# An audio tower on one core: the selection's key lows, its chunk order and the written-out mixes

## The chip, the core and the metric

The kernel runs on one core of a Trainium2 chip. A core has five engines with an instruction queue each: TensorE (PE in the rows; PEld is its weight load) multiplies, VectorE (DVE) and ScalarE (ACT) work element by element, GpSimd (POOL) does so too and issues indirect transfers, SyncE (SP) issues transfers. All of them work from the core's SBUF; products of TensorE land in PSUM. The metric is device microseconds (us) from the first to the last instruction and what lies around them; three runs of the kernel before give 2438.22 in the median (2437.72 to 2438.75).

## The reference

The input `x` is 8 batches of 4096 tokens of 128 numbers. The stages, in the order in which they run:

```python
scores = einsum('bsd,d->bs', x, W[0]) + b[0]        # selection: the 16 best of each block of 128
h = the selected tokens                             # 8 x 512 tokens
h = h + retention(layernorm(h))                     # 4 heads, decayed sums
h = h + mix1(layernorm(h))                          # 8 experts, the best 1 per token
k = video_embeds @ Wk.T + bk                        # cross attention: 128 videos of 64 frames
v = video_embeds @ Wv.T + bv
h = h + cross(layernorm(h), k, v)                   # softmax within each video, mean over videos
h = h + mix2(layernorm(h))                          # 8 experts, the best 2 per token, layer norm of each
```

Keys and values of the cross attention don't depend on the tokens. The kernel computes them during the selection, while `x` streams in.

## The kernel before

Each stage is a block of code with one function per engine; engines wait for each other by counting semaphores alone, each runs its own list in order, and a stage ends when all five have ended. No scheduler moves anything: the order on each engine is the order of the code.

**The selection** (`select_and_project`). Two streams run side by side, in 16 steps called chunks.

The tokens: `x` lies as 256 blocks of 128 tokens, 128 blocks to a half. A chunk is 16 tokens of each of a half's 128 blocks, 1 MB; chunks 0 to 7 are the first half. SyncE loads chunk c + 4 when chunk c is reduced (L312). The product of a chunk with the weights is done by VectorE for every fourth chunk (L372) and by GpSimd for the others (L348), into one of three places; VectorE sums each token's 128 products (`tensor_reduce`, L375). GpSimd may write its place again when the chunk that last used it is reduced. After chunk 7, and again after chunk 15, VectorE chooses the 16 best of each block (`choose`, L391 to L400); SyncE writes the row numbers out (L322) and reads them back turned (L251), and GpSimd gathers the chosen rows (L257), two after each of its later products and the rest behind the last. The gathers of the second half belong to the next stage.

The embeddings: a chunk is 512 frames of video embeddings. ScalarE loads them four chunks ahead (L422). TensorE turns them (four transposes, L481), ScalarE copies the turned chunk to SBUF (L443), TensorE makes the keys of two heads (L487; each head's weights stand twice, so that both halves of the 128 partitions hold the same 64 numbers) and the values (L490). Keys are kept as two parts: ScalarE adds the bias and rounds (L449, the high part, on all 128 partitions), and VectorE writes on the upper 64 partitions what rounding lost (L383, the low part). VectorE adds the values' bias (L386). Values have two places in PSUM, keys one per head, so TensorE's key products of the next chunk wait for the lows.

On VectorE a chunk is therefore: its product if it is a fourth one, the reduce, the lows of both heads, the values' copy, and then the next chunk.

Weights: at its start ScalarE issues the loads of the key and value weights, four chunks of embeddings and nine late loads (query and output weights and the query bias, L426 to L433), which are needed at the stage's end.

**The mixes of experts** (`route_and_mix`, called with 1 and with 2). Tokens are sorted by expert into tiles of 128 rows, each expert's last tile padded; 4096 rows make up to 40 tiles here and 8192 up to 72 (`SLOT_TILES`). For each tile GpSimd gathers its rows (L1377) and scatters the finished tile (L1384), SyncE loads the expert's first weights, TensorE turns the rows and makes both products, ScalarE applies bias and relu, VectorE adds the second bias and, in the second mix, normalizes. Eight tiles are in flight. GpSimd's code is written out tile by tile; that of the other four engines is a loop of eight tiles per turn with the first and last turn written out, and its tile counts sit in registers.

Of the kernel before, what the change touches and what calls it, by code (L numbers as in the profile page):

```python
# [15 lines left out]
F32 = mybir.dt.float32  # L16
# [7 lines left out]
ds = bass.ds  # L24
# [236 lines left out]
def select_and_project(nc, a, K):  # L261

    with ExitStack() as ctx:
# [23 lines left out]
        psK = ps("psK", [P, H1, KC])  # L287
# [8 lines left out]
        key_highs, key_lows, values_done = sem("key_highs"), sem("key_lows"), sem("values_done")  # L296
        rows_chosen = sem("rows_chosen")
# [6 lines left out]
        with nc.Block() as block:  # L304
            @block.sync
            def _(sp):
# [19 lines left out]
                for c in range(4, HALF + 4):  # L326
                    load_next(c)
# [31 lines left out]
            def _(dve):  # L359
# [3 lines left out]
                dve.nop().then_inc(key_lows, H1)  # L363
                dve.nop().then_inc(values_done, 2)
                dve.wait_ge(consts_in, 48)
                steps.mark(dve.tensor_copy(K.ident_r[:], ident))
                def chunk(it, f, s):
# [18 lines left out]
                        dve.tensor_tensor(K.values[:, :, ds(c * SUB, SUB), :].rearrange("p h t e -> p t h e"),  # L386
                                          psV[:, s % 2, :].rearrange("p (t h e) -> p t h e", t=SUB, h=H1),
# [14 lines left out]
                for f in range(2):  # L402
                    with dve.Fori(0, TURNS // 2) as half:
                        steps.turn(half, 1)
                        for s in range(4):
                            chunk(half + f * (TURNS // 2), f, s)
                    steps.end(TURNS // 2)
                    choose(f)
                dve.wait_ge(qo_in, 16 * (5 + 2 * H1))
# [3 lines left out]
            def _(act):  # L413
# [12 lines left out]
                act.dma_start(wraw[:, 0, :], a["L1_attn_Wq"]).then_inc(qo_in, 16)  # L426
                for side in range(2):
                    for copy in range(2):
                        act.dma_start(wraw[:, 3 + side, copy * DH1:(copy + 1) * DH1],
                                      a["L1_attn_Wo"][:, side * DH1:(side + 1) * DH1]).then_inc(qo_in, 16)  # L430
                for h in range(H1):
# [9 lines left out]
                def chunk(c, s, ahead):  # L441
                    act.wait_ge(embT_ready, c + 1)
                    act.activation(embT[:, s % 2, :], psT[:, s % 2, :], ACT.Copy).then_inc(embT_copied, 1)  # L443
                    if ahead:

                        load(c + 4, s)
# [1611 lines left out]
```

## Time and profile before

| | us |
|---|---|
| median of three runs | 2438.22 |
| profiled execution | 2437.9 |
| its span, first to last instruction | 2436.0 |
| selection, to the next stage's first transfer | 0 to 131 |
| first mix, with the gathers that open it | 419 to 532 |
| cross attention and its surroundings | 532 to 2214 |
| second mix | 2214 to 2413 |

A row of the order in time has its start, its duration, the engine and line, what it writes and reads, how many like it were merged, and in brackets how long the engine had been idle before it and what ended that. ACTq and SPq are the issuing of transfers by those engines; an issue can be long because it must wait. A grouped row has the count, the busy time, the mean of one in ns, and the idle time before the group with what ended it.

### The profile page before, as it was taken

The numbers are of one execution on the slowest core, as the hardware profiler recorded it, in microseconds if no ns is written. First come the engines' busy times: TensorE is split into PE (matmuls) and PEld (weight loads), VectorE is DVE, ScalarE is ACT, GpSimd is POOL, SyncE is SP. The second block draws the span as 40 slices with busy tenths as digits, with TensorE's granted clock in tenths as the row PEclk, the third lists the DMA queues.
The fourth block names the chain that finished last, engine by engine and source line by source line (L and its number), as shares of the span: only waits on it lengthen the run. The fifth ranks groups of instructions, "written<-read, shape, count | busy, mean of one in ns | idle before, by whom it ended". The sixth has DMA issues, their size and how long they took to land. (4 is left out here: it accounts for less than half of the span.)

```text
span 2436.0 us, 49640 instructions
## 1 busy us (share of the span) xinstructions
PE 2101.1 (86%) x12135; PEld 1447.6 (59%) x12136; DVE 2015.8 (83%) x3447; ACT 1887.1 (77%) x6240; POOL 1591.6 (65%) x1721
## 2 busy tenths in 40 slices
PE   4651495958999999999999999999999999968993
PEld 2330375845666666666666666666666666568883
DVE  5958884127999999999999999999999999845664
ACT  2353454647999999999999999999999999847772
POOL 4667313754777776777777777677777677636773
PEclk9875795988999999999999999999999999967997
DMA  6410003540000000000000000000000000043555
GB/s 219 153 32 0 1 1 101 166 107 1 0 1 1 0 1 0 0 0 0 0 0 0 0 0 0 1 0 0 1 0 0 0 0 0 0 94 112 156 155 151
DMA packets 80013, 88.69 MB, mean 36 GB/s; under 512 B 22832, under 2 KB 56752, under 8 KB 77872
## 3 DMA queue, kind: packets, MB, share of 16 engines
q1 hardware_dynamic: 61248, 66.12, 9.2%
q0 software_dynamic: 8192, 16.87, 2.4%
q10 hardware_dynamic: 10480, 4.73, 0.7%
q14 instruction: 67, 0.55, 0.1%
q8 instruction: 26, 0.43, 0.1%
HBM read 74.01 MB, written 13.68 MB: 36 GB/s over the span
## 5 line engine op out<-in xcount | busy, mean ns | idle before, releaser
L1951 POOL TENSOR_TENSOR attend_weights<-attend_weights,attend_scales 128x512 f32<-128x512 f32 x1024 | 1046.8, 1043 | 448.7 <-DVE attend_scales L1863 448.7
L1840 DVE TENSOR_REDUCE attend_maxima<-attend_psL 128x16 fp32r<-128x1024 f32 x512 | 621.1, 1213 | 7.8 <-PE attend_psL L1762 7.7
L1911 ACT ACTIVATE attend_turned<-attend_psT 128x512 f32<-128x512 f32 x1024 | 551.8, 593 | 7.1 <-PE attend_psT L1781 4.3
L1857 DVE TENSOR_REDUCE attend_sums<-attend_weights 128x12 f32<-128x768 f32 (+1 forms) x512 | 550.9, 1076 | 3.8 <-ACT attend_weights L1894 3.6
L1781 PE MATMUL attend_psT<-consts,attend_weights 128*128 128x128 f32 x4096 | 533.3, 273 | 2.7 <-POOL attend_weights L1951 0.9
L1781 PEld LDWEIGHTS attend_psT<-consts,attend_weights 128*128 128x128 f32 x4096 | 476.2, 140 | 56.1 <-POOL attend_weights L1951 7.7
L1794 PE MATMUL attend_psA<-attend_turned,attend_chunk_values 128*64 128x512 f32 x2048 | 495.9, 605 | 0.8 <-ACT attend_turned L1911 0.8
L1761 PE MATMUL attend_psL<-keys,attend_q_high 128*128 (+1 forms) x1024 | 467.4, 456 | 13.4 <-ACT attend_weights L1905 11.5
L1762 PE MATMUL attend_psL<-keys,attend_q_low 128*128 (+1 forms) x1024 | 407.4, 398 | 0.0
L1897 ACT ACTIVATE attend_weights<-attend_weights 128x512 f32<-128x512 f32 x512 | 325.1, 635 | 83.0 <-DVE attend_weights L1850 72.6
L1850 DVE TENSOR_TENSOR attend_weights<-attend_psL,attend_maxima 128x512 f32<-128x512 f32 x512 | 338.3, 661 | 31.1 <-issue 0.2
L1761 PEld LDWEIGHTS attend_psL<-keys,attend_q_high 128*128 128x128 f32 x1024 | 192.5, 188 | 288.4 <-issue 201.8
L1903 ACT ACTIVATE attend_weights<-attend_psL,attend_maxima 128x64 f32<-128x64 f32 x1024 | 308.9, 317 | 10.6 <-DVE attend_maxima L1840 10.6
L1905 ACT ACTIVATE attend_weights<-attend_psL,attend_maxima 128x64 f32<-128x64 f32 x1024 | 241.9, 342 | 0.0
L1794 PEld LDWEIGHTS attend_psA<-attend_turned,attend_chunk_values 128*64 128x64 f32 x2048 | 124.0, 136 | 190.2 <-issue 190.2
L1903 ACT ACTIVATION_READ_ACCUMULATOR attend_weights<-attend_psL,attend_maxima 128x1 f32 x1024 | 211.5, 207 | 0.0
L1762 PEld LDWEIGHTS attend_psL<-keys,attend_q_low 128*128 128x128 f32 x1024 | 194.8, 190 | 18.0 <-issue 3.6
L1894 ACT ACTIVATE attend_weights<-attend_psL 128x512 f32<-128x512 f32 x256 | 149.4, 584 | 0.5 <-PE attend_psL L1771 0.5
L1467 ACT ACTIVATE moe2mix_hidT<-moe2mix_psH,moe_b 128x128 f32<-128x128 f32 x288 | 82.3, 368 | 43.8 <-PE moe2mix_psH L1411 43.8
L1954 POOL COPY attend_chunk_values<-values 128x256 f32 (+1 forms) x256 | 101.7, 397 | 0.0
L1771 PE MATMUL attend_psL<-attend_maxima,ident_r 128*128 128x512 f32 x256 | 97.6, 381 | 0.8 <-DVE attend_maxima L1840 0.8
L1863 DVE RECIPROCAL attend_scales<-attend_sums 128x32 f32<-128x32 f32 x256 | 90.4, 353 | 8.9
(332 smaller groups left out, 2676.1 us busy)
## 6 DMA issues: line engine op xcount, KB each, us to landing
moe2mix_w_tile<-in_L_ffn_w_dram SPq DMA_DIRECT2D x72, 256.0 KB
select_xbuf<-in_x_dram SPq DMA_DIRECT2D x16, 1024.0 KB, 4.8
moe1mix_w_tile<-in_L_ffn_W_dram SPq DMA_DIRECT2D x40, 256.0 KB
select_emb<-L_attn_video_embeds_dram ACTq DMA_DIRECT2D x16, 256.0 KB, 4.4
moe2back_back<-result SPq DMA_DIRECT2D x8, 512.0 KB, 7.2
normed<-moe2route_normed SPq DMA_DIRECT2D x4, 520.0 KB, 8.5
normed<-moe1route_normed SPq DMA_DIRECT2D x4, 512.0 KB, 4.3
crossnorm_back<-result SPq DMA_DIRECT2D x8, 256.0 KB, 5.8
```

The lines of the kernel that those rows point to most:

```text
L1761: pe.matmul(psL[:, j, :], q_high[h][:, tile], K.keys[:, ds(key, KC)], start=True, stop=False, skip_group_check=True)
L1762: pe.matmul(psL[:, j, :], q_low[h][:, tile], K.keys[:, ds(key, KC)], start=False, stop=(SHIFTED_BY[j] != "TensorE"), skip_group_check=True ...
L1781: mm = pe.matmul(psT[:, j % 2, k * P:(k + 1) * P], weights[:, 4 * parity + j, k * P:(k + 1) * P], ident, is_transpose=True, start=(k == 0) ...
L1794: mm = pe.matmul(psA[part, :], chunk_values[:, parity, k, :], turned[:, parity, k, :], start=(first and k < 2), stop=(k >= SUB - 2), skip_ ...
L1840: dve.tensor_reduce(maxima[:, both, :].rearrange("p j v -> p (j v)"), psL[:, both, :].rearrange("p j (v f) -> p (j v) f", f=FR), X, ALU.ma ...
L1850: dve.tensor_tensor(videos(weights[:, 4 * parity + j, :]), videos(psL[:, j, :]), maxima[:, j, :, None].bitcast(F32).to_broadcast([P, VC, F ...
L1857: dve.tensor_reduce(sums[:].rearrange("p j v -> p (j v)")[:, left], weights[:].rearrange("p j (v f) -> p (j v) f", f=FR)[:, left], X, ALU. ...
L1897: act.activation(into, into, ACT.Exp).then_inc(exped, 1)
L1903: ins = act.activation(into[:, video], psL[:, j, video], ACT.Exp, bias=shift, accum_out=sums[:, 4 * parity + j, v:v + 1])
L1905: ins = act.activation(into[:, video], psL[:, j, video], ACT.Exp, bias=shift)
L1911: act.activation(turned[:, parity, :, j * P:(j + 1) * P], psT[:, j % 2, :].rearrange("p (k q) -> p k q", k=SUB), ACT.Copy).then_inc(turned ...
L1951: pool.tensor_tensor(w, w, scales[:, s, :, None].to_broadcast([P, VC, FR]), ALU.mult).then_inc(normalised, 1)
```

## The change

In the selection:

- The lows move from VectorE to TensorE and ScalarE. The key products stay open in PSUM; TensorE multiplies the rounded highs by a negative identity (`minus_r`, new, written by VectorE at the start) onto them (`take_high`), which leaves the rest that rounding lost without its bias, and ScalarE adds the bias and writes the upper half (`low`).
- The keys get two places in PSUM per head instead of one.
- TensorE turns the embeddings of chunk c + 1 ahead of the products of chunk c, and ScalarE copies them ahead too.
- VectorE copies the values of chunk c - 2 after the reduce of chunk c (`keep_values`).
- The nine late loads move from ScalarE's queue to SyncE's, between the loads of chunks 5 and 6 of `x`.
- The loops of the selection are written out.

In both mixes the loops are written out, and the number of tiles is `full`, the most that the padding can need: 39 and 71. GpSimd's code, already written out, changes in that number alone.

```diff
-        psK = ps("psK", [P, H1, KC])
+        psK = ps("psK", [P, 2, H1, KC])
+        minus_r = sb("minus_r", [P, P], F32R)
...
# SyncE
-                for c in range(4, HALF + 4):
+                load_next(4)
+                load_next(5)
+                sp.dma_start(wraw[:, 0, :], a["L1_attn_Wq"]).then_inc(qo_in, 16)
...
+                for c in range(6, HALF + 4):
                     load_next(c)
# VectorE
+                dve.tensor_scalar(minus_r[:], ident, -1.0, None, ALU.mult).then_inc(minus_set, 1)
...
-                        for h in range(H1):
-
-                            dve.wait_ge(key_highs, c * H1 + h + 1)
-                            cols = ds(c * KC + h * KEYS, KC)
-                            dve.scalar_tensor_tensor(K.keys[64:P, cols], psK[64:P, h, :], bk2[64:P, h:h + 1],
-                                                     K.keys[64:P, cols].bitcast(F32), ALU.add, ALU.subtract).then_inc(key_lows, 1)
+                def keep_values(c):
                         dve.wait_ge(values_ready, c + 1)
...
                 for f in range(2):
...
+                            chunk(it, f, s)
+                            if it * 4 + s >= 2:
+                                keep_values(it * 4 + s - 2)
                     choose(f)
+                keep_values(CHUNKS - 2)
+                keep_values(CHUNKS - 1)
# ScalarE
+                def low(c):
+                    for h in range(H1):
+                        act.wait_ge(highs_taken, c * H1 + h + 1)
+                        act.activation(K.keys[64:P, c * KC + h * KEYS:c * KC + h * KEYS + KC], psK[64:P, c % 2, h, :], ACT.Identity,
+                                       bias=bk2[64:P, h:h + 1]).then_inc(key_lows, 1)
...
+                turned(0)
+                for c in range(CHUNKS):
+                    if c + 1 < CHUNKS:
+                        turned(c + 1)
+                    if c > 0:
+                        low(c - 1)
                     for h in range(H1):
                         act.wait_ge(keys_ready, c * H1 + h + 1)
...
# TensorE
+                def take_high(c):
+
+                    for h in range(H1):
+                        pe.wait_ge(key_highs, c * H1 + h + 1)
+                        pe.matmul(psK[:, c % 2, h, :], minus_r[:], K.keys[:, c * KC + h * KEYS:c * KC + h * KEYS + KC],
+                                  start=False, stop=True, skip_group_check=True).then_inc(highs_taken, 1)
...
+                turn_rows(0)
+                for c in range(CHUNKS):
+                    if c + 1 < CHUNKS:
+                        turn_rows(c + 1)
+                    if c > 0:
+                        take_high(c - 1)
+                    pe.wait_ge(embT_copied, c + 1)
+
+                    pe.wait_ge(key_lows, (c + 1) * H1)
...
# the mixes
-            turns = tiles // RING
-            MARKS = 3 if last else 0
+            full = (top * N + E * (P - 1)) // P
+            assert full <= tiles
...
-                    for t in range(tiles + BEHIND):
-                        if t + RING < tiles:
+                    for t in range(full + BEHIND):
+                        if t + RING < full:
```

How it moves the instructions is seen at three places. First VectorE in the selection, before: one chunk that GpSimd has multiplied, from its reduce to its values. Names in brackets are the semaphores waited for; REGISTER_ALU rows count the loop.

```order
L375 ISA [waits select_pool_products]
L375 TENSOR_REDUCE select_scores<-select_prod 128x16
L381 ISA
L383 ISA [waits select_key_highs]
L383 SCALAR_TENSOR_TENSOR keys<-select_psK,select_bk,keys 64x512
L381 REGISTER_ALU
L383 ISA [waits select_key_highs]
L383 SCALAR_TENSOR_TENSOR keys<-select_psK,select_bk,keys 64x512
L385 REGISTER_ALU
L386 ISA [waits select_values_ready]
L386 TENSOR_TENSOR values<-select_psV,select_bv_all 128x4x2x64
```

The same engine in the changed kernel, from its product of chunk 0 to its product of chunk 4 and the copy behind it.

```order
L384 TENSOR_TENSOR select_prod<-select_xbuf,select_wtok 128x2048 [waits select_x_in0]
L387 TENSOR_REDUCE select_scores<-select_prod 128x16 [waits select_select_steps]
L387 TENSOR_REDUCE select_scores<-select_prod 128x16 [waits select_pool_products,select_chunks_reduced]
L387 TENSOR_REDUCE select_scores<-select_prod 128x16 [waits select_pool_products]
L393 TENSOR_TENSOR values<-select_psV,select_bv_all 128x4x2x64 [waits select_values_ready]
L387 TENSOR_REDUCE select_scores<-select_prod 128x16 [waits select_pool_products]
L393 TENSOR_TENSOR values<-select_psV,select_bv_all 128x4x2x64 [waits select_values_ready]
L384 TENSOR_TENSOR select_prod<-select_xbuf,select_wtok 128x2048 [waits select_x_in0]
L387 TENSOR_REDUCE select_scores<-select_prod 128x16 [waits select_select_steps]
L393 TENSOR_TENSOR values<-select_psV,select_bv_all 128x4x2x64 [waits select_values_ready,select_chunks_reduced]
```

The two lows and their waits for highs are gone from each chunk, and three reduces stand ahead of the first copy of values.

Second ScalarE at the start, before: from the embeddings' loads to the first turned chunk.

```order
L422 DMA select_emb<-in_L_attn_video_embeds_dram 128x4x128 x4
L426 DMA select_wraw<-in_L_attn_Wq_dram 128x128
L429 DMA select_wraw<-in_L_attn_Wo_dram 128x64 x4
L433 DMA bq<-in_L_attn_bq_dram 64x1 x4
L437 ACT_TABLE_LOAD
L437 ACTIVATE select_wk<-select_psT 128x64 x4
L439 ACTIVATE select_wvT<-select_psT 128x128
```

The changed kernel, from the same loads to the highs of chunk 1 (L454 copies a turned chunk, L467 writes highs, L445 lows).

```order
L431 DMA select_emb<-in_L_attn_video_embeds_dram 128x4x128 x4
L438 ACT_TABLE_LOAD
L438 ACTIVATE select_wk<-select_psT 128x64 x4
L440 ACTIVATE select_wvT<-select_psT 128x128
L454 ACTIVATE select_embT<-select_psT 128x512
L431 DMA select_emb<-in_L_attn_video_embeds_dram 128x4x128
L454 ACTIVATE select_embT<-select_psT 128x512
L431 DMA select_emb<-in_L_attn_video_embeds_dram 128x4x128
L467 ACTIVATE keys<-select_psK,select_bk 128x512 x2
L454 ACTIVATE select_embT<-select_psT 128x512
L431 DMA select_emb<-in_L_attn_video_embeds_dram 128x4x128
L445 ACTIVATE keys<-select_psK,select_bk 64x512 x2
```

The nine late loads have left the place between the embeddings' loads and the table load, and two chunks are copied ahead of the first highs.

Third TensorE, before: one chunk of the loop and the transposes of the next.

```order
L481 MATMUL select_psT<-consts,select_emb 128x128 x4
L483 REGISTER_ALU
L485 REGISTER_ALU
L487 MATMUL select_psK<-select_embT,select_wk 128x512 x2
L490 MATMUL select_psV<-select_wvT,select_embT 128x128 x4
```

The changed kernel: the transposes of chunks 0 and 1, then chunk 0 and chunk 1.

```order
L503 MATMUL select_psT<-consts,select_emb 128x128 x8
L516 MATMUL select_psK<-select_embT,select_wk 128x512 x2
L519 MATMUL select_psV<-select_wvT,select_embT 128x128 x4
L503 MATMUL select_psT<-consts,select_emb 128x128 x4
L493 MATMUL select_psK<-keys,select_minus_r 128x512 x2
L516 MATMUL select_psK<-select_embT,select_wk 128x512 x2
L519 MATMUL select_psV<-select_wvT,select_embT 128x128 x4
```

The transposes stand a chunk ahead, and from chunk 1 on two matmuls that subtract the highs of the chunk before stand ahead of the key products.

## Rows read from the trace of the kernel before

**Rows 1.** Busy time by stretch, selection: us, each engine (instructions), PEclk, DMA share, GB/s.
```profile
0.00:131.00 131.00, 65.07 (x261) 40.66 (x262) 93.06 (x91) 34.51 (x61) 73.70 (x32) 0.89 0.52 176
```

**Rows 2.** Grouped lines of the selection: xcount | busy us, mean ns | idle before.
```profile
L375 DVE TENSOR_REDUCE select_scores<-select_prod 128x2048 f32 x16 | 36.5, 2279 | 2.0 <-POOL select_prod L348 1.1 <-DVE select_prod L372 0.8
L383 DVE SCALAR_TENSOR_TENSOR keys<-select_psK,select_bk,keys 64x512 f32 x32 | 23.4, 756 | 21.5 <-ACT keys L449 20.2 <-DVE select_scores L375 0.8
L449 ACT ACTIVATE keys<-select_psK,select_bk 128x512 f32 (+1 forms) x32 | 22.0, 687 | 53.0 <-PE select_psK L487 53.0
...
L386 DVE TENSOR_TENSOR values<-select_psV,select_bv_all 128x512 f32 x16 | 11.1, 692 | 0.8 <-PE select_psV L490 0.2
...
L443 ACT ACTIVATE select_embT<-select_psT 128x512 f32<-128x512 f32 x16 | 9.6, 597 | 13.1 <-PE select_psT L481 13.1
```

**Rows 3.** The tile of products: duration ns min/median/max, first and last start.
```profile
L348 POOL TENSOR_TENSOR select_prod<-select_xbuf,select_wtok x12: 4497/4524/6556, 12.8 to 114.2; 128x2048 f32<-128x2048 f32 x12
L372 DVE TENSOR_TENSOR select_prod<-select_xbuf,select_wtok x4: 2279/3506/4720, 9.9 to 100.4; 128x2048 f32<-128x2048 f32 x4
```

**Rows 4.** Order in time, all engines, start of the selection.
```profile
12.80 8.96 POOL L348 TENSOR_TENSOR select_prod<-select_xbuf,select_wtok 128x2048 f32<-128x2048 f32 x2 [12.37 <-DMA select_xbuf<-in_x_dram]
15.26 3.38 ACTq L426 DMA_DIRECT2D select_wraw<-in_L_attn_Wq_dram  x1
...
20.61 2.69 ACTq L433 DMA_DIRECT2D bq<-in_L_attn_bq_dram  x4
23.33 1.28 ACT L437 ACT_TABLE_LOAD   x1 [23.20 <-issue]
...
25.61 1.11 PE L481 MATMUL select_psT<-consts,select_emb 128*128 128x128 f32 x4 [8.98 <-ACT select_wvT L439]
...
27.49 3.77 PE L487 MATMUL select_psK<-select_embT,select_wk 128*128 128x512 f32 x4 [0.77 <-ACT select_embT L443]
...
30.56 0.76 DVE L383 SCALAR_TENSOR_TENSOR keys<-select_psK,select_bk,keys 64x512 f32 x1 [15.88 <-ACT keys L449]
31.06 1.91 PE L490 MATMUL select_psV<-select_wvT,select_embT 128*128 128x128 f32 x8
```

**Rows 5.** Order in time, VectorE and GpSimd around chunks 5 and 7.
```profile
45.39 11.03 POOL L348 TENSOR_TENSOR select_prod<-select_xbuf,select_wtok 128x2048 f32<-128x2048 f32 x2 [4.71 <-DVE select_scores L375]
...
66.76 2.27 DVE L375 TENSOR_REDUCE select_scores<-select_prod 128x2048 f32 x1
...
69.18 8.98 POOL L348 TENSOR_TENSOR select_prod<-select_xbuf,select_wtok 128x2048 f32<-128x2048 f32 x2 [5.40 <-DVE select_scores L375]
```

**Rows 6.** Order in time, GpSimd's first and last gather of the selection.
```profile
88.94 1.14 POOL L257 DMA_INDIRECT hidden<-in_x_dram,rowidx  x1 [10.78 <-DMA rowidx<-chosen_rows]
...
127.70 0.94 POOL L257 DMA_INDIRECT hidden<-in_x_dram,rowidx  x1 [0.30 <-issue]
```

**Rows 7.** Tiles of x, then of embeddings: a load from issue to landing.
```profile
DMA to landing us min/median/max: 4.5/4.8/14.3
...
DMA to landing us min/median/max: 2.6/4.4/16.4
```

**Rows 8.** First mix: order in time of GpSimd, then the grouped line of gathers.
```profile
470.14 0.97 POOL L1377 DMA_INDIRECT moe1mix_rows<-normed,moe_source  x1 [0.30 <-issue]
471.41 0.99 POOL L1384 DMA_INDIRECT result<-moe1mix_result,moe_target  x1 [0.30 <-issue]
...
L1377 POOL DMA_INDIRECT moe1mix_rows<-normed,moe_source x40 | 38.6, 966 | 18.7 <-issue 11.3 <-POOLq L1113 4.5 <-DVE moe1mix_result L1520 2.9
```

**Rows 9.** Busy time by stretch as in rows 1: retention, first routing, second mix.
```profile
340.00:360.00 20.00, 19.81 (x132) 15.82 (x132) 17.91 (x73) 11.31 (x42) 3.78 (x7) 1.00 0.01 2
...
380.00:400.00 20.00, 16.79 (x84) 16.43 (x84) 6.37 (x34) 10.13 (x24) 3.02 (x3) 0.50 0.52 125
...
2280.00:2320.00 40.00, 36.98 (x297) 34.43 (x298) 24.86 (x123) 28.06 (x109) 30.55 (x32) 1.00 0.53 156
```

**Rows 10.** Grouped line of cross attention: a matmul with the rounded identity.
```profile
L1771 PE MATMUL attend_psL<-attend_maxima,ident_r 128*128 128x512 f32 x256 | 97.6, 381 | 0.8 <-DVE attend_maxima L1840 0.8
```

More of the change, by code:

```diff
@@ L402, in _ @@
                 for f in range(2):
-                    with dve.Fori(0, TURNS // 2) as half:
-                        steps.turn(half, 1)
+                    for it in range(f * (TURNS // 2), (f + 1) * (TURNS // 2)):
                         for s in range(4):
-                            chunk(half + f * (TURNS // 2), f, s)
-                    steps.end(TURNS // 2)
+                            chunk(it, f, s)
+                            if it * 4 + s >= 2:
+                                keep_values(it * 4 + s - 2)
                     choose(f)
+                keep_values(CHUNKS - 2)
+                keep_values(CHUNKS - 1)
                 dve.wait_ge(qo_in, 16 * (5 + 2 * H1))
@@ L425, in _ @@
                     load(s, s)
[L426 to L431, printed above, removed]
-                    for part in (slice(0, 64), slice(64, P)):
-                        act.dma_start(K.bq2[part, h:h + 1], column(a["L1_attn_bq"][h * DH1:(h + 1) * DH1])).then_inc(qo_in, 16)
                 act.wait_ge(weightT_ready, 2)
@@ L1361, in load @@
                         sp.dma_start(w1_tile[:, s % W1S, :], w1_of[:, ds(e, 1), :].rearrange("d a f -> d (a f)")).then_inc(w1_in[s % W1S], 16)
-                    for s in range(W1S):
-                        load(s, s)
-                    with sp.Fori(0, turns - 1) as it:
-                        for s in range(RING):
-                            sp.wait_ge(hid_ready, it * RING + (s + 1))
-                            load(it * RING + (s + W1S), s)
-                    for s in range(RING - W1S):
-                        sp.wait_ge(hid_ready, tiles - RING + s + 1)
-                        load(tiles - RING + s + W1S, s)
+                    for t in range(full):
+                        if t >= W1S:
+                            sp.wait_ge(hid_ready, t - W1S + 1)
+                        load(t, t)
                 @block.gpsimd
@@ L1413, in first_product, with second_product @@
                         mm.then_inc(hid_ready, 1)
[L1415 removed]
+                    def second_product(t):
+                        s, [e] = t, experts(pe, t, 1)
                         pe.wait_ge(hidT_done, t + 1)
[L1417 removed]
+                        if t >= 2:
                             pe.wait_ge(mixed_used if last else result_ready, t - 1)
@@ L1547, in _ @@
                     dve.wait_ge(weights_in, weights_landed)
-                    e = experts(dve, 0, RING)
-                    for s in range(RING):
-                        begin(s, s, e[s], None)
-                        if s > 0:
-                            finish(s - 1, s - 1, e[s - 1], s == 1)
-                    with dve.Fori(1, turns) as it:
-                        steps.turn(it - 1, RING * MARKS)
-                        for s in range(RING):
-                            t = it * RING + s
-                            if s == 0:
-                                before, own = experts(dve, t - 1, 2)
-                            else:
-                                before, [own] = own, experts(dve, t, 1)
-                            begin(t, s, own, it)
-                            finish(t - 1, (s - 1) % RING, before)
-                    steps.end(turns - 1)
-                    finish(tiles - 1, RING - 1, experts(dve, tiles - 1, 1)[0])
+                    own = None
+                    for t in range(full):
+                        earlier, [own] = own, experts(dve, t, 1)
+                        begin(t, own)
+                        if t > 0:
+                            finish(t - 1, earlier)
+                    finish(full - 1, own)
         if not last:
```

147 lines of the change are left out of this document (68 added, 79 removed).

## The prediction

> **What bounds the kernel now.** I read the stretches by stage first, then the grouped lines of the selection, then its order in time, then the two mixes. The change touches the selection (0 to 131 us) and the two mixes of experts; cross attention, the largest stage, is only pushed along. In the selection no engine is full: VectorE is busy 93.06 us of 131, GpSimd 73.70, TensorE 65.07, ScalarE 34.51 [rows 1]. So waits decide, and the order in time shows three different ones.
>
> At the start ScalarE issues the nine late weight loads from 15.26 to 23.30 us, then loads its table, and only then can the first embeddings be turned, at 25.61. VectorE, which must correct the key lows of chunk 0 before it may reduce chunk 1, waits 15.88 us for them although GpSimd had the products of chunks 1 and 2 ready at 21.76 [rows 4]. From there to 69.03, the end of chunk 7's reduce [rows 5], VectorE is nearly full: reduces of 2.28 us, two lows of 0.76 and a values copy of 0.69 in each chunk [rows 2]. After the first choice GpSimd is the late one: its first gather begins at 88.94 and the last of sixteen, with five products among them, ends at 128.64 [rows 6]; the stage ends with that.
>
> In the mixes GpSimd has one gather and one scatter per tile, 0.97 and 0.99 us with 0.30 of issue ahead of each, 2.56 us in all, back to back; over the forty tiles of the first mix its gathers wait 2.9 us in all for results [rows 8].
>
> I count against the profiled execution, 2437.9 us for a span of 2436.0; the median of the runs is 2438.22, 0.3 above it.
>
> **The start of the selection.** Without the nine issues ScalarE's table load (1.28 us) can begin at 15.26 and end near 16.55. Before, TensorE turned embeddings 1.0 us after that load's end; the weights it needs came through TensorE at 15.96 to 16.62, so the copies end near 17.7. The other condition is the embeddings. They were issued from 5.07 us on and an embeddings load lands 2.6 to 16.4 us after its issue [rows 7], 21.5 at the worst. I take 18.2, near the lower end, as before the first transpose waited for the weights' copies and not for embeddings [rows 4].
>
> From there TensorE at the durations of its first chunk [rows 4]: two chunks' transposes, 2 x 1.11, to 20.4; the key products of chunk 0 (27.49 to 31.06, 3.57) to 24.0; its values products, 1.91, to 25.9. VectorE meanwhile reduces chunk 1 behind GpSimd's product (17.3) and chunk 2 (21.8), to 24.2, then waits for those values: copy 26.1 to 26.75, reduce of chunk 3 to 29.2. GpSimd's product 3 (21.8 to 26.3) is not late, as its place is free when chunk 1 is reduced. The product of chunk 5, which waits for reduce 3, began at 45.39 [rows 5]; now it can at 29.35.
>
> **Chunks 4 to 7.** VectorE's own product (chunk 4) takes 2.28 us alone and up to 4.72 where a GpSimd product runs; GpSimd's take 4.52, and up to 6.56 there [rows 3]. The two do not share: one waits for the other. So product 5 runs 29.35 to 33.9, VectorE's product 33.9 to 36.2, reduce 4 to 38.6, values to 39.3, reduce 5 to 41.65; GpSimd's product 6 ends at 40.5, product 7 (its place is free after reduce 5) runs 41.8 to 46.3, and reduce 7 ends at 48.7. Before that was 69.03, so 20.3 us are gained: 16 of them by chunk 3, the rest because the lows are off VectorE.
>
> What hides the added work: per chunk TensorE now has 0.60 of transposes, two matmuls that subtract the highs, 1.98 of key products and 1.05 of values (the full-speed durations). The subtracting matmul has no row; the nearest is the 128x512 matmul with the rounded identity in cross attention, 0.38 us [rows 10]; at most it is a key product's two passes, 0.86, and for nothing it can't be had. I take 0.38: 4.4 us per chunk (bound 5.35). ScalarE has 0.60 + 2 x 0.69 + two lows at 0.69 (a low has half the partitions and the same columns) = 3.36 [rows 2], plus waits, under 4.4. With values two behind, TensorE's values of chunk 4 must end before 44.6 and do at about 44; those of chunk 5 have until the first choice. If the matmuls cost the upper bound, chunk 4's values come 2 to 3 us late and the gain is 2.5 less.
>
> **From chunk 7 to the end of the stage nothing is gained.** GpSimd goes straight from reduce 7 to products 9 and 10 (8.98 us at 69.18 [rows 5]), the choice, the rows' way through memory, and from 88.94 on gathers and products without a gap of note. The sixteen lows that leave VectorE there (16 x 0.76 = 12 us) are off the path: 59.6 us from 69.03 to 128.64, before and after. ScalarE's and TensorE's tail (last lows, query and output weights) ends, by the same durations, some 2 us ahead of the last gather. So the stage is 20.3 us shorter.
>
> **The mixes.** Written out, they run 39 and 71 tiles where the loops, bound to turns of eight, ran 40 and 72. Each dropped tile is a gather and a scatter, 2.56 us, on the engine that sets the pace: 5.1 us. The register work that goes from the other engines is hidden by GpSimd's pace.
>
> The Trainium skill, Runtime: NRT & Kernel Launch, section Instruction fetch mechanics, says that a taken branch out of the fetched window stalls while straight code streams behind execution. By that rule leaving the loops would give more than the one tile. The row speaks against: five turns of the loops cost GpSimd no more than those 2.9 us [rows 8], so a stall of another engine there is hidden, and the sum stays.
>
> Sum: 2437.9 - 20.3 - 5.1 = 2412.5 us.
>
> **Rivals.**
> (1) The late weights, now in SyncE's queue, hold back x. They stand between the loads of chunks 5 and 6. If they take the 8.04 us they took on ScalarE, from 20.2, chunk 6 is issued at 28.2 instead of 24.2. An x load lands 4.5 to 14.3 us after its issue, 4.8 in the median [rows 7]: 33.0 is in time for product 6 at 36.2, 42.5 is 6.3 too late, and with the products behind it 5.3 us of the gain go: 2417.8. For it speaks that the same nine were slow to issue while x was in flight [rows 4]; against, that the worst landing belongs to the first loads, four deep. A rule of the Trainium skill bears on the same place: DMA: Bandwidth & Descriptors, section Queues, rings and completion order, has each DMA engine take turns between queues by packets, which would slow the small embeddings beside a denser x. By it the embeddings would land late; even 16.4 us fits their lead of four chunks of 4.4, so the sum stays.
> (2) VectorE is the pace to the end: then the second half gives another 12 us, 2401. Against it rows 6, where GpSimd has no gap to give.
> (3) TensorE's clock falls otherwise in the stages behind. At the higher level (granted 1.00) TensorE is 99% busy, 19.81 of 20 us, at 340 us; at 380 us it is 16.79 busy at 0.50 [rows 9]. A stage that begins 20 us earlier may see its level change at another point: 5 us more or less at the lower level in the first stretch costs or gives half of it; the second at full clock gives up to 8. So 2404 to 2417.
> (4) Slower: the written-out mixes run short of instructions. Place: TensorE, 110 tiles; it is 36.98 us busy in 40 [rows 9], 2.37 of 2.56 per tile, so 0.19 us of slack. Each microsecond of stall per tile beyond that costs 110 us. The point from which it decides: 25.4 / 110 + 0.19 = 0.42 us per tile; at 0.7 it is 2412.5 + 110 x 0.51 = 2469. Against it: the stretch at 340 us is code without a loop too, at 99% busy.
> (5) That the change doesn't do what it says: embeddings or x feed too slowly for the earlier start, TensorE's start falls at 21.5, values at 29.3, and 3 to 12 of the 20.3 us are lost: 2416 to 2424.
>
> **Chances.** Forecast, 2409 to 2416 (start between 17.7 and 18.8, matmul between its bounds): 0.64. Rival 1: 0.08. Rival 2: 0.03. Rival 3: 0.11, half each way. Rival 4: 0.04. Rival 5: 0.10. The range of 2404 to 2421 leaves out rival 4, rival 2 and part of 5 and 3. Within 0.2% (4.9 us) is what a measurement of this kernel can't tell from no change; faster than that is every case but rival 4 and the far end of 5: faster 0.94, same 0.02, slower 0.04.
>
> **What would show it.** Right: ScalarE's table load near 15.3; first embeddings turned near 18.2; VectorE's first wait for values below 3 us; reduce 7 ending near 48.7; first gather near 68.6 and last near 108.3; GpSimd still at 2.56 us per tile, with 39 and 71 gathers. Wrong: a wait of GpSimd for x (rival 1), a first gather that moves while the last moves further (rival 2), TensorE idle on embeddings or matmuls at half speed behind 30 us (rival 5), GpSimd waiting for results in mid-mix (rival 4).

## The result, and the profile after

The changed kernel takes 2401.79 us (median of 6 runs, 2397.09 to 2403.23) where the kernel before takes 2437.59 (6 runs, 2433.74 to 2438.75): a ratio of 0.9852, 95% interval 0.9839 to 0.9865. That is 36 us faster; forecast were 25.7, and the time lies 2.2 us below the low end of the range. The profiled execution has a span of 2399.3 us, 36.7 less than before. Set side by side, the starts and ends of the stages in the two traces say where these came from:

| up to | before | after | ahead | gained here | forecast here |
|---|---|---|---|---|---|
| end of the last gather of the selection | 128.64 | 108.83 | 19.8 | 19.8 | 20.3 |
| first update of the rows in retention | 286.0 | 267.6 | 18.4 | -1.4 | 0 |
| first gather of the first mix | 419.2 | 401.1 | 18.1 | -0.3 | 0 |
| last scatter of the first mix | 522.7 | 502.1 | 20.6 | 2.5 | 2.56 |
| first key product of cross attention | 562.1 | 541.4 | 20.7 | 0.1 | 0 |
| last key product of cross attention | 2115.2 | 2084.0 | 31.2 | 10.5 | 0 |
| first gather of the second mix | 2214.3 | 2182.6 | 31.7 | 0.5 | 0 |
| last scatter of the second mix | 2406.5 | 2370.0 | 36.5 | 4.8 | 2.56 |
| end | 2436.0 | 2399.3 | 36.7 | 0.2 | 0 |

The selection and the first mix went as forecast. The miss is cross attention, a stage whose code the change does not touch, and to a smaller part the second mix.

**The selection.** Order in time of the changed kernel, the steps that answer to [rows 4 to 6] (start, length, engine, line, in brackets the wait ahead):

```profile
15.29 1.28 ACT L438 ACT_TABLE_LOAD   x1 [15.29 <-issue]
...
18.84 1.09 PE L503 MATMUL select_psT<-consts,select_emb 128*128 128x128 f32 x4 [2.15 <-DMA select_emb<-L_attn_video_embeds_dram]
...
19.96 0.60 ACT L454 ACTIVATE select_embT<-select_psT 128x512 f32<-128x512 f32 x1 [2.50 <-PE select_psT L503]
...
22.12 1.11 PE L503 MATMUL select_psT<-consts,select_emb 128*128 128x128 f32 x4 [2.19 <-DMA select_emb<-L_attn_video_embeds_dram]
...
27.40 0.69 DVE L393 TENSOR_TENSOR values<-select_psV,select_bv_all 128x512 f32<-128x512 f32 x1 [3.41 <-PE select_psV L519]
28.01 2.27 DVE L387 TENSOR_REDUCE select_scores<-select_prod 128x16 f32<-128x2048 f32 x1
...
47.09 2.29 DVE L387 TENSOR_REDUCE select_scores<-select_prod 128x16 f32<-128x2048 f32 x1 [1.33 <-POOL select_prod L360]
...
69.25 1.14 POOL L257 DMA_INDIRECT hidden<-in_x_dram,rowidx  x1 [10.73 <-DMA rowidx<-chosen_rows]
...
107.89 0.94 POOL L257 DMA_INDIRECT hidden<-in_x_dram,rowidx  x1 [0.30 <-issue]
```

VectorE's first wait behind the reduces fell from 15.88 us to 3.41. Chunk 7's reduce ends at 49.38 (before: 69.03), and from there to the last gather's end the stage takes 59.5 us, as it did (59.6). The lows have moved: in the grouped lines of the selection they are a group of ScalarE and one of TensorE, and VectorE has none.

```profile
L467 ACT ACTIVATE keys<-select_psK,select_bk 128x512 fp32r<-128x512 f32 x32 | 20.6, 684 | 3.7 <-PE select_psK L516 3.3
L445 ACT ACTIVATE keys<-select_psK,select_bk 64x512 fp32r<-64x512 f32 x32 | 20.1, 676 | 1.2 <-PE select_psK L493 0.7
...
L493 PE MATMUL select_psK<-keys,select_minus_r 128*128 128x512 f32 x32 | 12.4, 469 | 0.0
```

**Retention** took 1.4 us longer, and the rise of TensorE's clock accounts for it. Its matmuls begin at 273.8 before and at 254.0 after. The busy time by stretch of the two kernels (columns as in [rows 1]; the granted clock is the third number from the end), the kernel before first:

```profile
260.00:280.00 20.00, 5.87 (x18) 3.62 (x18) 14.02 (x18) 7.66 (x17) 4.26 (x3) 0.53 0.00 0
```

```profile
260.00:280.00 20.00, 19.71 (x123) 14.99 (x122) 15.84 (x64) 11.46 (x44) 3.26 (x6) 0.96 0.00 1
```

A mean of 0.53 between the levels 0.50 and 1.00 puts the rise at 278.8, one of 0.96 at 261.6: 5.0 us behind the first matmul before, 7.6 after. That is 2.6 us more of busy TensorE at half speed, worth 1.3 by this estimate. It is not tied to the change: over the fourteen kernels listed below the rise comes 4.8 to 8.0 us behind the first matmul and the first update of the rows 12.1 to 13.7 us behind it, later where the rise is later, with the old selection as with the new.

**Cross attention.** Waits of ScalarE and TensorE in this stage, kernel before (us in total, times, longest):

```profile
ACT attend_weights L1897 <- issue: 10.2, 6, 1.8
...
ACT attend_turned L1911 <- issue: 2.7, 6, 0.6
...
PE attend_psL L1761 <- ACT attend_weights L1905: 11.5, 8, 2.0
```

The same TensorE wait in the changed kernel, whose ScalarE has no wait for "issue" there at all:

```profile
PE attend_psL L1759 <- ACT attend_weights L1903: 3.7, 2, 1.9
```

"Issue" means that ScalarE waited for nothing that the profile shows. Six times says where: ScalarE's outer loop runs seven turns, and the six stand one turn (about 195 us) apart, each just behind the branch back. Order in time of ScalarE, kernel before, at one of them:

```profile
948.12 1.07 ACT L1911 ACTIVATE attend_turned<-attend_psT 128x512 f32<-128x512 f32 x2
951.00 0.63 ACT L1897 ACTIVATE attend_weights<-attend_weights 128x512 f32<-128x512 f32 x1 [1.82 <-issue]
```

And between 900 and 2050 us, where every engine runs loops and no new code, the DMA queues of the kernel before show this (packets, MB, share):

```profile
q14 instruction: 30, 0.25, 0.1%
```

In the changed kernel:

```profile
DMA packets 0, 0.00 MB, mean 0 GB/s; under 512 B 0, under 2 KB 0, under 8 KB 0
```

Thirty packets of 8 KB are five a turn in six turns. In the turn above three of the five move within 5 us of the branch back, the first at 949.1, as ScalarE's wait begins. Instructions already run are fetched again in each turn. A rule of the Trainium skill stands behind this row (Runtime: NRT & Kernel Launch, section Instruction fetch mechanics): a taken branch whose target has left the fetched window stalls until it is fetched. The trace agrees: the wait of 1.82 us stands behind a branch that is taken, with a packet in it.

**The mixes.** GpSimd's gather and scatter in mid-mix, and its grouped line, answer to [rows 8]: same pace, 39 gathers, the same 2.7 us of waiting for results.

```profile
464.96 0.96 POOL L1402 DMA_INDIRECT moe1mix_rows<-normed,moe_source  x1 [0.30 <-issue]
466.23 0.99 POOL L1409 DMA_INDIRECT result<-moe1mix_result,moe_target  x1 [0.30 <-DVE moe1mix_result L1527]
...
L1402 POOL DMA_INDIRECT moe1mix_rows<-normed,moe_source x39 | 37.7, 967 | 18.5 <-issue 11.3 <-POOLq L1143 4.5 <-DVE moe1mix_result L1527 2.7
```

The second mix differs at its end, where no gathers are left and VectorE sets the pace. Its first operation of the last tiles, kernel before, comes every 2.15 us:

```profile
2397.88 0.29 DVE L1523 TENSOR_TENSOR moe2mix_result<-moe2mix_psY,moe_b 128x128 f32<-128x128 f32 x1 [0.35 <-PE moe2mix_psY L1426]
2400.03 0.29 DVE L1523 TENSOR_TENSOR moe2mix_result<-moe2mix_psY,moe_b 128x128 f32<-128x128 f32 x1 [0.36 <-PE moe2mix_psY L1426]
```

and every 1.94 in the changed kernel:

```profile
2363.32 0.29 DVE L1530 TENSOR_TENSOR moe2mix_result<-moe2mix_psY,moe_b 128x128 f32<-128x128 f32 x1 [0.20 <-issue]
2365.26 0.29 DVE L1530 TENSOR_TENSOR moe2mix_result<-moe2mix_psY,moe_b 128x128 f32<-128x128 f32 x1
```

From the last gather's start to the last scatter's start 19.0 us became 16.9. How much of this the loops explain is seen in the experiment on the tiles.

### The profile page after: what moved, and what is told of

Its sections match the earlier page's. It is cut to its first block and busy times, and to the rows that moved or that the text cites. A ratio compares the mean times of both kernels' runs of the same rounds, so it can differ in the third digit from the quotient of the medians.

```text
span 2399.3 us, 48330 instructions
## 1 busy us (share of the span) xinstructions
PE 2095.0 (87%) x12131; PEld 1449.3 (60%) x12131; DVE 1987.5 (83%) x3406; ACT 1899.5 (79%) x6259; POOL 1588.3 (66%) x1717
## 5 line engine op out<-in xcount | busy, mean ns | idle before, releaser
L1792 PEld LDWEIGHTS attend_psA<-attend_turned,attend_chunk_values 128*64 128x64 f32 x2048 | 124.3, 136 | 190.1 <-issue 190.1
```

Source lines behind the costliest of these rows:

```text
L1792: mm = pe.matmul(psA[part, :], chunk_values[:, parity, k, :], turned[:, parity, k, :], start=(first and k < 2), stop=(k >= SUB - 2), skip_ ...
```

## The experiments

Times are medians, ratios are to the kernel before on the same chip, with 95% intervals. Where a loop "begins" is the number of ScalarE instructions ahead of it in the compiled program. "Packets" are those of instructions between 900 and 2050 us.

**Does the place of ScalarE's loop make cross attention slow?** Four kernels move that loop and nothing else, by instructions that only add to an unused semaphore, put on ScalarE ahead of the stage (here with one, in the changed kernel; the others have 80 and 16 in the kernel before, and 80 in the changed one):

```
                     act.nop().then_inc(normT_copied, 2)
+                    for _ in range(1):
+                        act.nop().then_inc(pad, 1)
```

One instruction in the changed kernel:

> One instruction that only adds to an unused semaphore is put on ScalarE ahead of cross attention; nothing else differs from the changed kernel. Code-place theory: a turn of ScalarE's outer loop in cross attention is 329 instructions of 64 bytes; instructions come in pieces of 8 KB, 128 instructions, and a turn that touches four pieces fetches them again in each of its later turns while one that touches three does not. With the start of the loop 23 instructions behind a border in the compiled program of the changed kernel and 24 in the one before, the border that fits both traces is the one where 24 is one too many; so one instruction brings back six stalls of ScalarE (1.8 and 0.5 us each) and about 10.5 us, to 2412, with five instruction packets of 8 KB a turn between 900 and 2050 us. Rival, TensorE's clock or the earlier start of the stage gave the 10.5 us: no change, 2402.

2399.05 us, ratio 0.9843 [0.9827, 0.9860], no packets. My form of the theory fell: the loop begins at 1432 here and at 1176 in the kernel before, 256 apart, and only the latter fetches again, so borders every 128 instructions are out. (The selection's first gather began at 65.51 here, 3.7 us earlier than in the profile of the changed kernel; the experiment with the choice first explains it.)

Eighty in the kernel before:

> Eighty such instructions on ScalarE ahead of cross attention, in the kernel before; they lie in a 20 us wait of ScalarE. Code-place theory: the loop then begins 8 instructions behind a border in place of 56 and touches three pieces; cross attention is 10.5 us shorter, 2427, without instruction packets from 900 to 2050 us. Rival (the clock, or the stage's earlier start): no change or the cost of the eighty instructions, 2437 to 2440.

2434.1 us, 0.9986 [0.9976, 0.9995]: 29 packets (the thirtieth comes at 2051.1 us, just behind the stretch), the 10.2 us of ScalarE's waits still there, the 2.7 gone and cross attention 3.3 us shorter. A miss too, but the place changed the stall.

Sixteen in the kernel before:

> Sixteen instructions that only add to an unused semaphore, on ScalarE ahead of cross attention, in the kernel before; they lie in a 20 us wait of ScalarE. The runs so far refuted borders every 128 instructions: the loop of cross attention begins 1176, 1256 and 1401 instructions into ScalarE's program in the three kernels whose turns fetch again, 1206, 1431 and 1432 in the three whose turns do not. Place theory, second form: borders are some 124 to 127 instructions apart in the place where they matter, which fits all six; sixteen more (1192) then fall among the good ones: no instruction packets between 900 and 2050 us, cross attention 10 us shorter, 2427. Rival, history: what fetches again goes with the selection of the kernel before, whose loops leave ScalarE's instruction store in another state, and the place has no say: 30 packets, 2437.

2426.94 us, 0.9949 [0.9932, 0.9965]: 11.8 us from sixteen instructions that do nothing, 9.7 of them in cross attention by the traces. No packets, and no wait for "issue":

```profile
DMA packets 0, 0.00 MB, mean 0 GB/s; under 512 B 0, under 2 KB 0, under 8 KB 0
```

Eighty in the changed kernel:

> Eighty such instructions in the changed kernel, at the same place. Place theory, second form: the loop then begins at 1511, among the bad ones for borders 124 to 127 apart: 30 instruction packets between 900 and 2050 us, six stalls of ScalarE, 5 to 11 us more, 2407 to 2412. History: no packets there, 2401.

2405.65 us, 0.9864 [0.9847, 0.9880]. The intervals of this ratio and of the changed kernel's overlap, so the time alone does not decide; the trace does. The packets are back, so are ScalarE's six waits, and cross attention is 5.4 us longer:

```profile
q14 instruction: 30, 0.25, 0.1%
...
ACT attend_weights L1897 <- issue: 9.7, 6, 1.7
```

The last two together refute the rival: the selection of the kernel before can be without the stalls, the new one can have them. All fourteen kernels, with cross attention from its first to its last key product:

| kernel | loop begins | packets | us |
|---|---|---|---|
| late loads moved alone | 1167 | 30 | 1550.1 |
| before | 1176 | 30 | 1553.1 |
| before, 16 more | 1192 | 0 | 1543.4 |
| new selection, old mixes | 1206 | 0 | 1545.1 |
| before, 80 more | 1256 | 29 | 1549.8 |
| old selection, new mixes | 1401 | 30 | 1548.0 |
| changed | 1431 | 0 | 1542.6 |
| choice first; rows first | 1431 | 0; 0 | 1541.9; 1542.8 |
| changed, 1 more | 1432 | 0 | 1543.4 |
| lows on VectorE | 1438 | 0 | 1541.5 |
| late loads back | 1440 | 0 | 1541.7 |
| all tiles | 1442 | 0 | 1541.1 |
| changed, 80 more | 1511 | 30 | 1548.0 |

Packets and length go together in every row. How far apart the borders are stays open: under the theory that a turn which touches one piece more is fetched again, every distance from 116 to 127 instructions fits all rows, and 128 does not. That the stalls cost 9.7 us in the kernel before and 5.4 in the changed one is for the most part the second set of waits, which only the kernel before has (2.7 us): without it, with 80 instructions more, cross attention is 3.3 us shorter, and the six waits alone cost the other 6.4.

**Which half of the change gave what?** The new selection with the mixes of before, and the reverse (each takes the functions of the one kernel into the other).

> The new selection with the mixes of the kernel before (loops, 40 and 72 tiles). Selection: 19.8 us, as in the changed kernel's trace (last gather of the selection ends near 108.8). Code-place theory: ScalarE's loop in cross attention begins 86 instructions behind a border, so its six stalls stay: 2418 in all, up to 2 more by the clock in retention. Rival, that the earlier start of cross attention gave the 10.5 us there: 2407.

2407.57 us, 0.9878 [0.9861, 0.9894], no packets: near the rival's number, but for the other reason. By the fallen form the loop stood at a bad place; in fact it stands at a good one, and 8.0 us of the gain are cross attention. First gather at 70.4, 18.6 ahead of before.

> The selection of the kernel before with the mixes written out, 39 and 71 tiles. One tile fewer in each is 2 x 2.56 us; the tail of the second mix gives 2.2 more, as in the changed kernel's trace. Code-place theory: ScalarE's loop in cross attention begins 25 instructions behind a border, touches three pieces, and its six stalls go: 10.5 us; 2420 in all. Rival, that the earlier start of cross attention or the selection gave them: 2430.

2426.43 us, 0.9953 [0.9936, 0.9969], 30 packets: bad place, so only 5.1 of the 10.5 us came, with the second set of waits gone. Neither half owns them; they belong to how much code of ScalarE stands ahead of the loop. Both also take 140 us in place of 142.3 from the first statistics behind the selection to retention's first matmul; over all kernels that stretch lies between 139.9 and 143.6, unexplained.

**Is a tile worth 2.56 us?** The mixes written out, with all 40 and 72 tiles:

```
-            full = (top * N + E * (P - 1)) // P
+            full = tiles
```

> Changed kernel, mixes written out but with all 40 and 72 tiles. Theory: a tile is worth GpSimd's 2.56 us, so 5.1 us more than the changed kernel, 2407; leaving the loops as such gives about 2.2 us at the end of the second mix, where VectorE's step per tile went from 2.15 to 1.94 us, and this stays. Rival: the loops' end, not the tile, was what cost, and the dropped tile brings nothing beyond noise: 2402. ScalarE's loop in cross attention begins at 1442, a good place by the place theory's second form, so no stalls there by either theory of them.

2404.84 us, 0.9864 [0.9848, 0.9881], between the two forecasts; the interval overlaps the changed kernel's, so the time does not decide. From first gather to last scatter the mixes take 102.3 and 190.6 us: 1.3 and 3.2 more than in the changed kernel, 4.5 in all against 5.1, and 1.2 and 1.6 less than the loops of before. But the same loops behind the new selection (the kernel with the old mixes above) take 102.4 and 190.7, no more than here: behind the same selection the traces show the dropped tile, and nothing for leaving the loops. The end of the second mix, from the last gather's start to the last scatter's, says the same: 17.1 us with the loops behind the new selection, at VectorE's step of 2.15, and 17.6 written out behind the old one, at 1.94. So the shorter step comes from leaving the loops, but the 2.1 us at that end are not shown to. The split is rough: over all kernels the mix with 39 tiles takes 99.8 to 101.7, the one with 71 takes 187.4 to 190.1, the loops 102.4 to 104.2 and 190.7 to 193.2.

**What made the selection start earlier?** The nine late loads put back on ScalarE:

> Changed kernel with the nine late weight loads back on ScalarE, ahead of its table load. Theory of the prediction: ScalarE issues them from 15.3 to 23.3, the first embeddings are copied near 25.6 in place of 19.96, and all that follows to the last gather moves by the same 5.6 us: 2407. Rival, that the turn ahead and GpSimd's products hide it: under 2 us. ScalarE's loop in cross attention begins at 1440, a good place, so no stalls there.

2405.69 us, 0.9865 [0.9849, 0.9882]. Table load at 23.36, first embeddings copied at 26.60, and chunk 1's already at 27.45, so that less than the first shift arrives: the first gather begins 4.65 us later.

```profile
26.60 0.60 ACT L454 ACTIVATE select_embT<-select_psT 128x512 f32<-128x512 f32 x1 [1.21 <-PE select_psT L503]
...
73.90 1.14 POOL L257 DMA_INDIRECT hidden<-in_x_dram,rowidx  x1 [10.91 <-DMA rowidx<-chosen_rows]
```

The same loads moved alone, in the kernel before:

> Kernel before with nothing but the nine late loads moved to SyncE, between the loads of chunks 5 and 6. Theory: ScalarE's table load begins near 15.3, the first embeddings are copied near 20, first lows near 25 in place of 30.56, so 5 to 6 us at chunk 3 and, as VectorE is full from there, the same at the last gather: 2432. Rival, that the late start was the whole wait: up to 16 us, 2421. ScalarE's loop in cross attention begins at 1167, a bad place, so its six stalls stay in either case.

2428.07 us, 0.9959 [0.9945, 0.9973]; first lows at 24.54 (before: 30.56), first gather at 83.01, 5.9 us ahead, as expected. The rest of the 9.8 us is not the selection: 3.0 in cross attention, whose second set of waits is gone, and 1.7 ahead of retention.

The key lows on VectorE again, in the changed kernel (its step per chunk; TensorE's subtraction is taken out):

```
                 def keep_values(c):
+                        for h in range(H1):
+                            dve.wait_ge(key_highs, c * H1 + h + 1)
+                            cols = slice(c * KC + h * KEYS, c * KC + h * KEYS + KC)
+                            dve.scalar_tensor_tensor(K.keys[64:P, cols], psK[64:P, c % 2, h, :], bk2[64:P, h:h + 1],
+                                                     K.keys[64:P, cols].bitcast(F32), ALU.add, ALU.subtract).then_inc(key_lows, 1)
```

> Changed kernel with the key lows on VectorE again, two chunks behind with the values; TensorE no longer subtracts. Forty instructions on ScalarE ahead of cross attention keep its loop at a good place (1438). Theory: VectorE is nearly full from 27.4 to 49.4 in the changed kernel (some 2 us idle), so six chunks of 1.51 us of lows delay chunk 7's reduce by 6 to 7 us and the last gather by as much or a little more: 2408 to 2412. Rival, that the gain was the earlier start alone and the lows fit beside GpSimd's products: under 2 us, 2402.

2404.39 us, 0.9861 [0.9845, 0.9878]; first gather at 73.17, 3.9 later, not 6 to 7: part of the 9 us of lows fell where VectorE waited anyway, for the values (3.41 us in the changed kernel) or inside its own product for GpSimd's (5.61 us there, 4.72 here). So of the 19.7 us by which the first gather moved, about 5 go back when the loads go back and about 4 when the lows do. If the parts simply add, some 11 are left to turning ahead, the second bank of keys and the values two behind, which I did not take apart. These shares rest on one trace each: both intervals overlap the changed kernel's, and the same selection has its first gather between 65.51 and 70.42 in four other kernels.

**Can the choice be faster?** In the changed kernel the first choice's two TENSOR_SCALARs take 4.26 and 2.67 us, with GpSimd's products running; and the numbers of the chosen rows are loaded at 63.47, behind a load of x that waited for chunk 8's reduce. Both edits together:

```
+                    if c == HALF + 1:
+                        pool.wait_ge(rows_chosen, 1)
                     pool.wait_ge(x_in[c % 4], (c // 4 + 1) * 16)
...
                 put_rows(0)
-                load_next(HALF + 4)
                 get_rows(sp, K, 0)
+                load_next(HALF + 4)
```

> Changed kernel with two edits: GpSimd waits for the first choice before it begins product 9, and SyncE loads the chosen rows' numbers ahead of chunk 12 of x. Theory: in the changed kernel VectorE's two TENSOR_SCALARs of the choice took 4.26 and 2.67 us beside GpSimd's products 9 and 10, against 0.28 and 0.23 in the second choice, where no product runs; and the row numbers wait behind the load of chunk 12, which waits for chunk 8's reduce. Without both the choice ends near 52.2, products 9 and 10 with VectorE's product 8 between them end near 63.6, and the first gather begins there (69.25 in the changed kernel's trace, 65.5 in the one with one instruction more), the last gather ends near 103.2 in place of 108.8: 2396. Rival: GpSimd's 2.7 us of added waiting and the rows' way through memory eat it; first gather 66 to 69, no change.

2394.26 us, 0.9822 [0.9806, 0.9838], 7.5 us faster than the changed kernel. Changed kernel first, then this one:

```profile
49.89 4.26 DVE L399 TENSOR_SCALAR select_scores<-select_scores,select_btok 128x128 f32<-128x128 f32 x1
...
63.47 0.43 SPq L251 DMA_DIRECT2D rowidx<-chosen_rows  x1
```

```profile
47.90 0.28 DVE L401 TENSOR_SCALAR select_scores<-select_scores,select_btok 128x128 f32<-128x128 f32 x1
...
50.23 10.98 POOL L362 TENSOR_TENSOR select_prod<-select_xbuf,select_wtok 128x2048 f32<-128x2048 f32 x2 [5.16 <-DVE select_rows L408]
61.37 1.14 POOL L257 DMA_INDIRECT hidden<-in_x_dram,rowidx  x1 [0.17 <-issue]
```

GpSimd goes from its products straight to the gathers; the 10.73 us that it waited are gone. (In the kernel with one instruction more, GpSimd's product happened to begin at 50.05, just behind VectorE's first TENSOR_SCALAR, which then took 0.28 us; the first gather stood at 65.51.) The second edit alone:

> Changed kernel with one of the two edits of the version with the choice first: SyncE loads the chosen rows' numbers ahead of chunk 12 of x; GpSimd does not wait for the choice. Theory: the choice still meets GpSimd's products 9 and 10 and ends near 58.5 (54.7 where it slips in ahead), and only the wait for chunk 8's reduce goes, 2 to 3 us: first gather 65 to 67, 2399. Rival, that the order of the loads was the whole gain: first gather near 61 to 62, 2394.

2395.0 us, 0.9822 [0.9805, 0.9838]: the rival was nearer. The numbers are loaded at 60.06 and the first gather begins at 63.34, 5.9 us earlier, although the choice still ends near 58.6:

```profile
60.06 0.38 SPq L251 DMA_DIRECT2D rowidx<-chosen_rows  x1
63.16 6.04 SPq L314 DMA_DIRECT2D select_xbuf<-in_x_dram  x3
...
63.34 1.14 POOL L257 DMA_INDIRECT hidden<-in_x_dram,rowidx  x1 [4.75 <-DMA rowidx<-chosen_rows]
```

The load took 5.8 us from 63.47 and 3.3 from 60.06, where no load of x had been issued just ahead of it. From the end of chunk 7's reduce to the first gather it is 19.9 us in the changed kernel, 13.9 here and 14.0 with both edits: GpSimd's wait for the choice brings nothing. That the execution with both edits has its first gather 2.0 us earlier comes from its start, where the embeddings of chunk 1 were copied at 20.53 and not, as in the changed kernel, at 23.27.

## Why the prediction was wrong

**The selection: right but for its start.** Table load at 15.29 (15.3 forecast), chunk 7's reduce ends at 49.38 (48.7), first gather at 69.25 (68.6), last gather ends at 108.83 (108.3). The start missed by rival 5's mechanism, in a small size: the embeddings landed 6.1 us after their issue in the median (4.4 before), and TensorE waited some 2.2 us for each of the first two chunks. Their transposes began at 18.84 and 22.12 and not at 18.2 and 19.3, and VectorE waited 3.41 us and not under 3. TensorE's next chunks follow every 3.51 us (4.4 forecast), which made up for part of it by luck. The half that I held to be without gain took 59.5 us, though four products and not five stand among its gathers. That a part of it could be gained all the same, the order of the row numbers' load shows.

**"Cross attention, the largest stage, is only pushed along": the step that failed.** It gave 10.5 us of the 11 by which the sum fell short. The numbers stood in the trace of before: 12.9 us of ScalarE's waits for "issue", 30 packets of instructions in a stretch without new code. I had taken the rule on branches to the loops that the change removes and left out the loops that stay: their code lies elsewhere when the code ahead of them grows, and here by 255 ScalarE instructions. In the kernel before, sixteen instructions that do nothing took 9.7 us off the same stage. Which way it falls could have been stated only as a chance.

**The mixes: the first as forecast, the second 2.2 us better, and why stays open.** "The register work that goes from the other engines is hidden by GpSimd's pace" is borne out where loops and straight code follow the same selection: 102.4 and 190.7 us against 102.3 and 190.6. The second mix gained 4.8 us where the sum had 2.56, most of the rest at its end, where GpSimd waits for results and VectorE paces. Written out with 71 tiles that mix takes 187.4 to 190.1 us over the kernels, and the changed kernel's trace is the shortest of them, so part of this is the luck of one trace.

**The rivals.** Rival 2 names the measured time, 2401, but not its cause: first and last gather moved by the same 19.7 and 19.8 us. Rival 3 came in part, with a cost of 1.4 us in retention, which other kernels show with either selection. Rival 1 did not come: GpSimd's one wait for x is ahead of its first product. Rival 4 did not come: GpSimd's 2.7 us of waiting for results in the first mix is as before.

## What to carry to other kernels

Before a change of code length, look for an engine's waits for "issue" at its loops and for instruction packets in stretches that run only loops: these can come and go with any edit ahead of them, here for 5 to 10 us, and a few instructions that do nothing can remove them. Time such a change with the place of the loop moved both ways before its gain is put down to what it was meant to do. Where a chosen row's number travels through memory, issue its load ahead of the bulk loads of its queue; that alone was worth some 7 us here.

## What the runs showed of the hardware

A loop of ScalarE of 329 instructions ran the last six of its seven turns without any fetch in nine kernels and was fetched anew in each of them, five packets of 8 KB a turn, in five. Two pairs of these kernels differ in its place alone (1176 and 1192, 1431 and 1511); there cross attention took 9.7 and 5.4 us more with the fetches. One TENSOR_SCALAR of VectorE on 128x128 took 0.28 us alone and 4.26 where a product of GpSimd (128x2048) had begun 0.37 us ahead of it; in the kernel with one instruction more that product began 0.04 us behind it, and it took 0.28 again.
